# Graph attention layer: probability parts of six and four tiles, an earlier split of the skip weight, two products moved ahead of the first count

## The edit

The ten tiles of probabilities are handled in parts of six and four in place of five and five, for the transposes, the sends and the split alike. `HEAD_START` goes from 62 to 86, which puts the products B(0,0) and B(0,1) ahead of the first round; the rest is spread over the rounds anew. The low part of the first skip weight (`split_lo(4)`) is made before the first one-hot tile and not behind the first two, its high part behind the copies of M(0) on ScalarE. The high parts of the weights whose buffers are free before the first round are made ahead of it. `prepare_picks` goes from round 0 to round 4. The matmuls over zeros at the start are 20 in place of 15.

```diff
-WARM = 15
+WARM = 20
...
-TG = [(0, NT // 2), (NT // 2, NT)]
+PT_SPLIT = 6
+TG = [(0, PT_SPLIT), (PT_SPLIT, NT)]
...
-HEAD_START, TAIL = 62, 12
+HEAD_START, TAIL = 86, 12
...
-HI_AT = [-1] * HIS + [AT[last_user(n - HIS)] + (2 if LOADS[n][0] == SM else 1) for n in range(HIS, len(LOADS))]
+HI_AT = [-1] * HIS + [at + (at >= 0) + (LOADS[n][0] == SM) for at, n in
+                      ((AT[last_user(n - HIS)], n) for n in range(HIS, len(LOADS)))]
 LO_AT = [-1] * HIS + [at + 2 for at in HI_AT[HIS:]]
...
-SUMS_AT, MEAN_AT, SQUARES_AT, VAR_AT, SCALE_AT, RELU_AT, BACK_AT = 8, 14, 16, 22, 26, 27, AT[("B", H - 2, KT - 1)] + 2
+PICKS_AT, SUMS_AT, MEAN_AT, SQUARES_AT, VAR_AT, SCALE_AT, RELU_AT, BACK_AT = 4, 8, 14, 16, 22, 26, 27, AT[("B", H - 2, KT - 1)] + 2
...
# ScalarE, fold_and_count
-            for n in range(2, HIS):
+            for n in range(2, HIS - 1):
                 split_hi(n)
             for m in range(KT):
                 act.wait_ge(m0_done, m + 1)
                 nc.scalar.copy(o_parts["M"][:, m, :], bps[m][:, :]).then_inc(m0_taken, 1)
+            split_hi(HIS - 1)
             for item in WORK[0]:
                 take(item)
+            for n, at in enumerate(HI_AT):
+                if n >= HIS and at < 0:
+                    split_hi(n)
...
# VectorE, fold_and_count
             dve.wait_ge(ranges_ready, 1)
+            split_lo(HIS - 1)
...
             for r in range(ROUNDS):
                 for k in range(KW):
                     one_hots(KW * r + k)
-                if r == 0:
-                    split_lo(4)
+                if r == PICKS_AT:
                     prepare_picks()
```

## The program it belongs to

```python
h = relu(layernorm(x))                       # x: 1250 x 512 float32
q, k, v = h @ Wq + bq, h @ Wk + bk, h @ Wv + bv   # each 1250 x (4 heads x 512)
alpha = einsum('ehc,ehc->eh', q[dst], k[src]) / sqrt(512)   # 41250 edges
attn = softmax of alpha over the edges of each dst
agg = segment_sum(attn[:, :, None] * v[src], dst)
x_attn = agg + h @ Wskip + bskip             # 1250 x 2048
o = x_attn @ Wlin + blin + x_attn[:, :512]
out = x + gamma * (o - mean(o)) / sqrt(var(o) + 1e-5) + beta
```

## Where the time went without the edit

| what | value |
|---|---|
| median of 3 runs | 1005.53 us |
| the profiled execution: time, span | 1007.51 us, 1004.3 us |
| PE busy | 989.1 us (98%) |
| DVE busy | 619.4 us (62%) |
| ACT busy | 329.8 us (33%) |
| mean granted clock of the core | 0.998 |
| transposes of the probabilities (L1278), mean of one 128x640 | 1302 ns |
| high part of the probabilities (L1159), mean of one | 727 ns |
| low part of the probabilities (L1294), mean of one | 838 ns |
| weight loads of `wps` (L85) waiting for `pt_lo` | 8.1 us, 23 times, longest 0.8 |
| PE (L85, `wps`) waiting for `pt_lo` | 1.2 us, 3 times, longest 0.6 |

### Profiler output for the unedited kernel

One profiled execution on the slowest core, in us unless ns is written; L12 is line 12 of the kernel. 1 busy time (PEld: TensorE's weight loads), 2 busy tenths in 40 slices (PEclk: granted clock), 3 DMA queues, 4 the chain that ended last, 5 costly groups with the idle time before them and its releaser, 6 DMA issues.

```text
span 1004.3 us, 14781 instructions
## 1 busy us (share of the span) xinstructions
PE 989.1 (98%) x5070; PEld 816.8 (81%) x5070; DVE 619.4 (62%) x911; ACT 329.8 (33%) x488; POOL 86.5 (9%) x148
## 2 busy tenths in 40 slices
PE   8899999999999999999999999999999999999997
PEld 6688888788788888788888888888888888888886
DVE  6798789445566666583455565645555661566767
ACT  4445846313132222332222223322222222323332
POOL 3001111004100000010000001011000000050240
PEclk9999999999999999999999999999999999999999
DMA  8696754123144444321332334123323300523334
GB/s 303 228 281 200 244 147 156 41 101 152 68 125 150 138 146 142 125 106 56 118 104 84 92 98 162 42 68 111 91 82 103 103 0 0 178 79 103 103 90 142
DMA packets 79378, 122.03 MB, mean 122 GB/s; under 512 B 8623, under 2 KB 60073, under 8 KB 74726
## 3 DMA queue, kind: packets, MB, share of 16 engines
q1 hardware_dynamic: 54454, 98.20, 30.9%
q10 hardware_dynamic: 23184, 13.38, 5.1%
q0 software_dynamic: 1696, 9.90, 2.8%
HBM read 71.45 MB, written 23.78 MB: 95 GB/s over the span
## 4 chain that ended last, share of the span: by engine, by line
PE 93%; DVE 4%; DMA 1%; issue 1%; SPq 1%; DVEq 1%; ACT 0%; ACTq 0%
PE wps L85 17%; PE wps L86 17%; PE wps L87 17%; PE sps L86 9%; PE sps L87 9%; PE sps L85 9%; PE wbank L778 3%; PE prod L85 2%; PE prod L87 2%; PE prod L86 2%; PE bps L85 1%; PE bps L86 1%; PE bps L87 1%; DMA raw<-in_Wl 1%; DVE w_lo L486 1%
## 5 line engine op out<-in xcount | busy, mean ns | idle before, releaser
L86 PE MATMUL sps<-hT_lo,qt_hi 128*128 128x512 f32 (+1 forms) x480 | 168.6, 351 | 0.0
L87 PE MATMUL sps<-hT_hi,qt_lo 128*128 128x512 f32 (+1 forms) x480 | 168.4, 351 | 0.0
L85 PE MATMUL sps<-hT_hi,qt_hi 128*128 128x512 f32 (+1 forms) x480 | 168.1, 350 | 0.0
L85 PE MATMUL wps<-g_hi,pt_hi 128*128 128x512 f32 (+1 forms) x400 | 158.3, 396 | 1.3 <-DVE pt_lo L1294 1.2
L86 PE MATMUL wps<-g_lo,pt_hi 128*128 128x512 f32 (+1 forms) x400 | 156.5, 391 | 0.0
L87 PE MATMUL wps<-g_hi,pt_lo 128*128 128x512 f32 (+1 forms) x400 | 156.0, 390 | 0.0
L1266 DVE CUSTOM_DVE_ANT_0 sps<-sps,logs_in 128x1250 f32<-128x1250 f32 x40 | 58.7, 1468 | 132.9 <-PE sps L87 114.1
L1159 ACT CAST pt_hi<-by_col 128x640 fp32r<-128x640 f32 x80 | 57.8, 727 | 177.9 <-DMA by_col<-blocks 150.6
L1278 DVE STREAM_TRANSPOSE blocks<-probs 128x640 f32<-128x640 f32 x80 | 101.7, 1302 | 14.1 <-ACT probs L1144 13.3
L85 PEld LDWEIGHTS sps<-hT_hi,qt_hi 128*128 128x128 f32 x480 | 90.6, 189 | 14.1
L86 PEld LDWEIGHTS sps<-hT_lo,qt_hi 128*128 128x128 f32 x480 | 90.7, 189 | 14.0
(11 more groups left out here) (236 smaller groups left out, 1482.2 us busy)
## 6 DMA issues: line engine op xcount, KB each, us to landing
logs_in<-log_counts SPq DMA_DIRECT2D x40, 625.0 KB, 3.9
by_col<-blocks SPq DMA_DIRECT2D x160, 80.0 KB, 2.3
by_col<-blocks ACTq DMA_DIRECT2D x160, 80.0 KB, 2.6
log_counts<-log_round SPq DMA_DIRECT2D x40, 157.0 KB, 3.6
log_counts<-logs_in SPq DMA_DIRECT2D x10, 625.0 KB, 3.1
raw<-in_Wv SPq DMA_DIRECT2D x4, 1024.0 KB, 6.9
raw<-in_Ws SPq DMA_DIRECT2D x4, 1024.0 KB, 6.1
M_all<-m_out SPq DMA_DIRECT2D x16, 256.0 KB, 4.2
```

The costliest lines, as they stand in the source:

```text
L85: nc.tensor.matmul(out, l_hi, r_hi, start=start, stop=False, skip_group_check=True)
L86: nc.tensor.matmul(out, l_hi, r_lo, start=False, stop=False, skip_group_check=True)
L87: return nc.tensor.matmul(out, l_lo, r_hi, start=False, stop=stop, skip_group_check=True)
```

## On the chip

New time over old: 0.9887, so faster.

The changed kernel takes 993.79 us (993.02 to 997.21, 4 runs) against 1005.59 us before. The ratio is 0.9887 (95% interval 0.9861 to 0.9912): 11.8 us or 1.1% faster. That lies outside the forecast range, on the faster side. The two profiled executions differ by more, 14.5 us in time and 13.0 us in span, as that of the kernel before was 1.9 us slower than its median.

The account below looks back on a forecast made before the run. The prediction took TensorE to bound the kernel nearly everywhere. It summed -4.3 us (first stage), -0.7 us (inside attention tiles) and +1.2 us (head ends) to -3.8 us, or 1001.7 us, range 999.4 to 1004.2 us.

Parts of the forecast that it names:

- The waits and the lower clock around the first count cost 5.8 us and nearly all go.: First rounds: 4.1 us of TensorE waits plus 1.7 us lost to a clock of 0.79 should nearly all go.
- VectorE has less lead, so new waits of 1.5 us come up in rounds 5 and 6.: First stage: VectorE starts its one-hot tiles 2.28 us later, so TensorE waits 1.5 us anew; stage net -4.3 us.
- In a tile few of the small waits reach the matmuls: -0.7 us.: Attention stage: second part needed one tile later removes most small waits inside a tile, but few reach matmuls: -0.7 us.
- At the ends of three heads TensorE waits 0.4 us more for the longer first part: +1.2 us.: Ends of three heads: transpose and subtraction grow by a fifth, about 0.26 + 0.16 us each: +1.2 us.
- The five extra zeros count as nothing.: Kernel start: five extra matmuls over zeros cost nothing, because what follows waits for weights.
- The other side: Attention: longer first part delays TensorE in all 40 tiles, 16 us, about 1017 us; slower by over 0.2% given 0.06.

## Afterwards

### Why the prediction was wrong

The direction was right (0.80 for faster), the size was not: 3.8 us were forecast and 11.8 us measured. The main causes of the measured gain are two of about the same size. In the attention stage the second part of the probabilities had been late for TensorE's weight load in 23 of 40 tiles, and six and four puts the moment of need 0.68 us later: 5.3 us in the traces, and with the parts back at five and five alone the kernel lost 5.8 us (0.9945 of the time before in place of 0.9887). In the first stage the waits around the first count went away with the clock drop behind them: 6.9 us in the traces. The forecast for the first stage was 4.3 us, and for attention a loss of 0.5 us.

**"The waits and the lower clock around the first count cost 5.8 us and nearly all go." Right.** In the trace all of them are gone and the clock stays at 1.00. The stretch from the first product of A to the transposes of h (165.1 us before) became 6.9 us shorter. The rest are small items that the prediction left out: two rounds without a product save two gaps of 0.3 us between product and count (10.5 us over 40 rounds before, 9.9 us over 38 after); a matmul that had waited for ScalarE (0.3 us); and a wait inside the eighth round (0.24 us). Both halves of this part of the change are needed. Without the skip products ahead, the stretch is 4.1 us longer in the trace; with the skip split behind the first two one-hot tiles again, 5.7 us longer, of which 3.92 us are one wait and 1.5 us the clock.

Of the clock, the trace with the split moved back shows TensorE idle for 3.92 us, and a granted clock of 0.50, the lower of its levels (1.2 and 2.4 GHz), from the end of that pause until 40.50 us, while the matmuls started 0.43 us apart; in the changed kernel TensorE has no such pause, and the clock does not fall in the first stage.

**"VectorE has less lead, so new waits of 1.5 us come up in rounds 5 and 6." Wrong: there were none.** The step took VectorE's old pace as given and moved everything by one split of 2.28 us. But 1.84 us and 2.03 us of that old pace were pauses in which VectorE computed nothing. With the split put between the ranges and the first one-hot tile, the first pause is gone (it came back when only the split was moved back), so the split cost VectorE 0.4 us and not 2.3. Four tiles were ready at 37.95 us, where TensorE wanted the first at 38.93. That lead needed the two products: without them rounds 5 and 6 were 0.3 and 1.5 us longer than usual.

**"In a tile few of the small waits reach the matmuls: -0.7 us." Wrong, and the largest error: the attention stage gained 5.3 us net.** The waits for the low part of the probabilities were on the page before: 8.1 us in 23 waits of the weight loads, but 1.2 us in 3 waits of the matmuls, and the prediction went by the second number. Yet a late load holds its matmul up: at 520.39 us, in the second head, both start together, and the matmul stands 0.34 us behind the one before it and 0.34 us ahead of the next, in place of 0.23 us. This is neither counted as idle nor seen in PE's busy time, which was 200.00 of 200 us from 500 to 700 us. The trace before has 34 such widened distances in the attention stage, 5.3 us more than 34 usual ones; that of the changed kernel has 2, with 1.2 us. The difference of 4.1 us and many smaller ones of 0.01 to 0.05 us make the 5.3 us of the stage. In the first head six of the seven late loads waited 0.15 to 0.16 us and cost next to nothing, 0.02 to 0.05 us a tile; the loss came with the waits of 0.4 us in the second and third head and of up to 0.8 us in the last. The Trainium skill, "Perfetto Trace Analysis", section "Tensor Engine Instruction (MATMUL, LD_WEIGHTS)", says that the profiler estimates a matmul's end from the instruction's size and an SBUF delay rather than observing it. The trace agrees as far as it can show this: the matmuls overlap on paper (0.39 us long, 0.23 us apart), and their durations hide a gap of 0.1 us.

With parts of four and six the moment of need comes 0.68 us earlier than with five and five and the second subtraction is 0.14 us longer, and the stage took 22.6 us longer. The length of that subtraction alone could not do this, so it is mainly the moment of need that counts.

**"At the ends of three heads TensorE waits 0.4 us more for the longer first part: +1.2 us." Right in kind, three times too large (0.4 us in all).** It holds at the end of the first head, where the matmul's wait grew from 0.57 to 0.93 us. The later heads have no such wait in the changed kernel. The prediction had taken the one tile that it read for the end of every head.

**"The five extra zeros count as nothing." Right.** With 15 zeros the changed kernel took 994.01 us, with 20 on the same chip 993.90.

**The other side, "the longer first part meets TensorE in every tile", did not come about**: in the changed kernel's trace one matmul of the attention stage waits for a part, that at the end of the first head.

What stays open: the traces differ by 0.7 us before the first product of A. The changed kernel itself varies by 1 us there between two executions, so this is not put down to the change. Both pauses of VectorE stood behind a small operation and directly ahead of a one-hot tile, and wherever a split stands between the two they are missing, behind the picks in round 4 too; what VectorE's queue did in them is not shown. No run took the picks or the earlier high parts back alone, so a share of theirs in the 6.9 us is not known. In the last head the gain varies: a second execution of the changed kernel lost 1.0 us there and at the stage's start, so the 5.3 us are 4.4 us by that trace.

### What to carry to other kernels

Where TensorE looks fully busy, measure the distance between the starts of matmuls and read the waits of the weight loads; here a wait of 0.4 us that recurred from tile to tile cost more in all than any single stall in the list of matmul waits. When one buffer is handed over in two parts, size the first so that the second is due after it is ready, which need not be in halves: here one tile more in the first part gained 5 us, and one tile fewer lost 23 us. Before moving work on an engine, look at where it pauses, as the moved work may take the place of a pause.

### What the runs showed of the hardware that was not expected

- A weight load that waited 0.38 us beside a running matmul still cost 0.26 us a tile (13.87 us from scores to scores against 13.61 us), with PE shown busy all the while; one that waited 0.15 us cost 0.02 to 0.05 us (13.63 to 13.66 us).
- VectorE paused 1.84 us between the last small operation on the ranges and the first one-hot tile, in the kernel before and with the split moved back. With a 2.3 us subtraction in between, the tile followed at once (33.08 us, behind a subtraction from 30.88 us that took 2.29 us). The same held behind the picks: 2.03 us of pause before, none with a subtraction between.
- With the skip split moved back, TensorE was idle for 3.92 us, and the granted clock was 0.50 from 37.25 us, the end of that stretch, to 40.50 us, a loss of 1.5 us beside the wait itself.
- A subtraction of 128x512 on VectorE that usually took 0.69 us took 1.86 us in two traces, both times with GpSimd's `x_late` instructions running beside it. In the first trace of the changed kernel one began at 878.66 us, just ahead of such an instruction (878.67 us); it took 0.68 us, and the GpSimd instruction 1.83 us in place of the usual 1.28. Whether the two engines hold each other up was not tested.
